# Squaring the clipped state and moving small ScalarE copies in a Runge-Kutta recurrence

**Profiler page.** How to read it: one execution, slowest core, us unless ns; L and a number is a source line. 1 busy time by engine, 2 the same in 40 slices (tenths; PEclk the granted TensorE clock), 3 DMA queues, 4 the chain that set the end, 5 groups by cost and what they waited for, 6 DMA issues and landing times.

```text
span 1649.1 us, 93755 instructions
## 1 busy us (share of the span) xinstructions
PE 1211.1 (73%) x33045; PEld 1035.4 (63%) x33045; DVE 1443.7 (88%) x11685; ACT 1098.1 (67%) x7553; POOL 1024.9 (62%) x3331
## 2 busy tenths in 40 slices
PE   4777777777777777777777777777777777777775
PEld 3666666666666666666666666666666666666665
DVE  7888888888888888888888888888888888888887
ACT  3666666666666666666666666666666666666665
POOL 2666666666666666666666666666666666666664
DMA  1000000000000000000000000000000000000000
GB/s 47 4 16 16 17 12 8 16 16 16 16 4 16 16 17 16 9 11 17 16 16 16 4 16 17 16 17 6 14 16 16 16 16 4 16 16 17 10 5 14
DMA packets 9745, 23.85 MB, mean 14 GB/s; under 512 B 548, under 2 KB 552, under 8 KB 9272
## 3 DMA queue, kind: packets, MB, share of 16 engines
q1 hardware_dynamic: 9272, 17.86, 4.1%
HBM read 9.47 MB, written 8.39 MB: 11 GB/s over the span
## 4 chain that ended last, share of the span: by engine, by line
DVE 67%; ACT 19%; issue 13%; DVEq 0%; DMA 0%; POOL 0%; PE 0%; POOLq 0%
DVE rough L492 14%; ACT t_hilo L302 14%; DVE t_hilo L459 13%; DVE pre L482 12%; DVE tf_ps L474 5%; DVE q_all L454 4%; DVE base_up L465 4%; ACT tf_ps L305 4%; DVE q_raw L500 4%; DVE v L486 3%; DVE y_nat L509 2%; DVE t_lo_top L459 2%; DVE q_ps L500 2%; ACT hd L290 0%; ACT q_m L297 0%
## 5 line engine op out<-in xcount | busy, mean ns | idle before, releaser
L242 PE MATMUL g_ps<-t_hilo,w_lo 128*128 128x16 f16 x12288 | 553.3, 175 | 194.4 <-ACT t_hilo L302 185.2
L302 ACT ACTIVATE t_hilo<-rough 128x32 f16<-128x32 f32 x2048 | 369.7, 226 | 431.5 <-DVE rough L492 414.3
L242 PEld LDWEIGHTS g_ps<-t_hilo,w_lo 128*128 128x128 f16 x12288 | 452.6, 105 | 273.0 <-ACT t_hilo L302 266.1
L247 PE MATMUL g_ps<-t_hilo,w_hi 128*128 128x32 f16 x12288 | 506.4, 189 | 1.8 <-DVE t_lo_top L459 0.9
L247 PEld LDWEIGHTS g_ps<-t_hilo,w_hi 128*128 128x128 f16 x12288 | 410.1, 105 | 20.7 <-DVE t_lo_top L459 2.0
L242 PE MATMUL g_ps_odd<-t_hilo,w_lo 128*128 128x16 f16 x4096 | 252.5, 177 | 217.6 <-ACT t_hilo L302 210.8
L459 DVE CUSTOM_DVE_ANT_1 t_hilo<-tf_ps,t_hilo 128x32 f16<-128x32 f32 x2048 | 308.2, 188 | 101.2 <-ACT tf_ps L305 42.5
L242 PEld LDWEIGHTS g_ps_odd<-t_hilo,w_lo 128*128 128x128 f16 x4096 | 188.8, 106 | 294.3 <-ACT t_hilo L302 294.3
L492 DVE SCALAR_TENSOR_TENSOR rough<-g_ps,pre 128x32 f32<-128x32 f32 x1536 | 253.9, 187 | 10.8 <-issue 1.4
L305 ACT ACTIVATE tf_ps<-q_ps 128x32 f32<-128x32 f32 x1536 | 210.9, 182 | 1.9 <-DVE q_ps L500 1.4
L500 DVE SCALAR_TENSOR_TENSOR q_ps<-g_ps,rough 128x32 f32<-128x32 f32 x1280 | 207.6, 195 | 1.1 <-issue 0.8
(11 more groups left out here) (81 smaller groups left out, 2276.6 us busy)
## 6 DMA issues: line engine op xcount, KB each, us to landing
x_nat<-in_x SPq DMA_DIRECT2D x32, 256.0 KB
out<-y_nat SPq DMA_DIRECT2D x32, 256.0 KB
c_nat<-in_L_cond_coupling SPq DMA_DIRECT2D x1, 1024.0 KB, 5.7
cond_nat<-in_cond SPq DMA_DIRECT2D x1, 32.0 KB, 5.4
bias_nat<-in_L_cond_bias SPq DMA_DIRECT2D x1, 2.0 KB
```

Source lines behind the costliest of these rows:

```text
L242: return pe.matmul(g_ps(n, j // HJ)[:, j % HJ, 1, :], w_lo[:, k, j * P:(j + 1) * P], t_hilo[n % 2][:, k, 0, :], start=(j % HJ == 0 and k = ...
L247: return pe.matmul(g_ps(n, j // HJ)[:, j % HJ, :, :], w_hi[:, k, j * P:(j + 1) * P], t_hilo[n % 2][:, k, :, :], start=False, stop=(k == J ...
L302: act.activation(t_hi(n, h), half(rough, h), ACT.Tanh, scale=one_over_s).then_inc(th_ready[h], 1)
```

**Timings so far.**

- median of 3 runs: 1653.35 us (1652.22 to 1653.44)
- profiled execution: 1651.08 us, span 1649.1 us
- busy: VectorE, TensorE, ScalarE, GpSimd: 1443.7 (88%), 1211.1 (73%), 1098.1 (67%), 1024.9 (62%) us
- the chain that ended last: DVE 67%, ACT 19%, issue 13%, POOL 0%, PE 0%
- granted TensorE clock: 1.0

**Reference program.**

```python
def _derivative(q, p, drive, coupling, bias):
    i_couple = jnp.tanh(q) @ coupling.T
    dq = q - q ** 3 / 3.0 - p + drive + i_couple + bias
    dp = EPSILON * (q + ALPHA - BETA * p)
    return (dq, dp)
...
    dq1, dp1 = _derivative(q, p, drive, coupling, bias)
    dq2, dp2 = _derivative(q + 0.5 * DT * dq1, p + 0.5 * DT * dp1, drive, coupling, bias)
    dq3, dp3 = _derivative(q + 0.5 * DT * dq2, p + 0.5 * DT * dp2, drive, coupling, bias)
    dq4, dp4 = _derivative(q + DT * dq3, p + DT * dp3, drive, coupling, bias)
    q_next = jnp.clip(q + DT / 6.0 * (dq1 + 2 * dq2 + 2 * dq3 + dq4), -CLAMP, CLAMP)
    p_next = jnp.clip(p + DT / 6.0 * (dp1 + 2 * dp2 + 2 * dp3 + dp4), -CLAMP, CLAMP)
...
x = x + q_trace
```

**Modification.** In stage 0 ScalarE squares the clipped state instead of `q_raw`, so the square stands behind the wait for the clip, and the cubic uses (square - 3) times the state, as in the other stages. `pre` of stage 0 then adds GpSimd's `base0`, which was made before too, and VectorE's `base0_up` is gone. The copies `y_q` and `y_r` move from stage 2 to stage 0, and GpSimd's `yi` ahead of `base2`. The copy `q1_v` moves from stage 1 to stage 2 and reads `q1_c` in place of `q_ps`; stage 1's small close waits for `q1_c`, once. The clip waits for the second half alone.

```diff
-                square(q_ps, q_raw)
                 act.wait_ge(q_clipped, step + 1)
+                square(q_ps, q0_of(step))
                 scaled(t["m_q"], q0_of(step), -LAM * MU).then_inc(m_q_ready, 1)
...
                 scaled(t["e_r"], r0, TWICE_R2[0] - 1.0).then_inc(e_r_ready, 1)
+                scaled(t["y_q"], q0_of(step), R_GAIN[1]).then_inc(y_q_ready, 1)
+                scaled(t["y_r"], r0, R_GAIN[0]).then_inc(y_r_ready, 1)
                 if s == 4 and c + 1 < NCH:
                     take_x(c + 1, 0)
...
                 scaled(t["q1_c"], q_ps, 1.0).then_inc(q1_c_ready, 1)
-                scaled(t["q1_v"], q_ps, R_GAIN[2]).then_inc(q1_v_ready, 1)
...
                 square(sq, q_ps)
+                act.wait_ge(q1_c_ready, step + 1)
+                scaled(t["q1_v"], t["q1_c"], R_GAIN[2]).then_inc(q1_v_ready, 1)
                 act.wait_ge(eq_ready, step + 1)
                 scaled(t["z"], t["eq"], THIRD).then_inc(z_ready, 1)
-                scaled(t["y_q"], q0_of(step), R_GAIN[1]).then_inc(y_q_ready, 1)
-                scaled(t["y_r"], r0, R_GAIN[0]).then_inc(y_r_ready, 1)
...
                 pool.tensor_tensor(t["e3"], t["e2"], q0_of(step), ALU.subtract).then_inc(e3_ready, 1)
+                if step + 1 < T:
+                    pool.wait_ge(y_r_ready, m)
+                    add(t["yi"], t["y_q"], t["y_r"], yi_ready)
...
                 if step + 1 < T:
-                    pool.wait_ge(y_r_ready, m)
-                    add(t["yi"], t["y_q"], t["y_r"], yi_ready)
                     pool.wait_ge(yi_ready, m)
...
             def clip_q(step):
-                for h in range(2):
-                    dve.wait_ge(q_ready[h], K * step + 1)
+                dve.wait_ge(q_ready[1], K * step + 1)
...
-            def first_base(step):
-                dve.wait_ge(e0_ready, step + 1)
-                dve.wait_ge(q_clipped, step + 1)
-                dve.scalar_tensor_tensor(t["base0_up"], q0_of(step), 1.0 + H, t["e0"], ALU.mult,
-                                         ALU.add).then_inc(base0_up_ready, 1)
...
-                    ins = dve.scalar_tensor_tensor(a_ps, q_ps, TOP_SQUARE if step else 3.0e38, q0_of(step), ALU.min, ALU.mult)
+                    ins = dve.scalar_tensor_tensor(a_ps, q_ps, -3.0, q0_of(step), ALU.add, ALU.mult)
...
-                dve.wait_ge(base0_up_ready if k == 0 else a_ready, step + 1 if k == 0 else n + 1)
-                on, ready = ((t["base0_up"], base0_up_ready), (t["base1"], base_ready[1]), (t["base2"], base_ready[2]),
+                dve.wait_ge(a_ready, n + 1)
+                on, ready = ((t["base0"], base_ready[0]), (t["base1"], base_ready[1]), (t["base2"], base_ready[2]),
                              (t["base3"], base_ready[3]))[k]
-                dve.wait_ge(a_ready if k == 0 else ready, n + 1 if k == 0 else step + 1)
+                dve.wait_ge(ready, step + 1)
...
-                if k == 1:
-                    dve.wait_ge(q1_v_ready, step + 1)
+                if k == 1 and h == 0:
+                    dve.wait_ge(q1_c_ready, step + 1)
...
-                    if k == 0:
-                        first_base(step)
```

More of the change, by code:

```diff
@@ L13 @@
 DT, EPSILON, ALPHA, BETA, CLAMP = 0.01, 0.08, 0.7, 0.8, 20.0
-TOP_SQUARE = CLAMP * CLAMP
 LO = 2048.0
@@ L125, in build @@
         r_new = sb("r_new", [P, J, B])[:, :, :]
-        names = ("m_r", "e_r", "y_r", "m_q", "y_q", "e0", "e2", "base0", "base0_up", "lz", "base1", "b2", "base2", "e3", "eq",
+        names = ("m_r", "e_r", "y_r", "m_q", "y_q", "e0", "e2", "base0", "lz", "base1", "b2", "base2", "e3", "eq",
                  "yi", "rz", "rv", "q1_m", "q1_v", "q1_c", "v2", "z", "base3")
@@ L159, in build @@
         m_q_ready, y_q_ready, eq_ready = sem("m_q_ready"), sem("y_q_ready"), sem("eq_ready")
-        z_ready, base0_up_ready = sem("z_ready"), sem("base0_up_ready")
+        z_ready = sem("z_ready")
         q1_m_ready, q1_v_ready, q1_c_ready = sem("q1_m_ready"), sem("q1_v_ready"), sem("q1_c_ready")
```

**Forecast.** Bound taken: one chain through VectorE (67%) and ScalarE (19%), TensorE 0%. Terms: 0.14 us in 255 steps, 36 us, less 6 us, about two thirds taken, 20 us; forecast 1633 us, range 1612 to 1657.

**After the run.** Run time went down by 1.2%.

| | before | after |
|---|---|---|
| median | 1653.38 us (1652.22 to 1653.44, 4 runs) | 1632.86 us (1632.49 to 1633.21, 4 runs) |
| ratio | | 0.9877, 95% interval 0.986 to 0.9895 |
| span of the profiled execution | 1649.1 us | 1631.2 us |
| instructions | 93,755 | 92,986 |
| busy VectorE | 1443.7 us | 1408.2 us |

A forecast was written before the change was run, and what follows sets the result against it.

The forecast's parts named there:

- the wait that the clip lost: Clip at the start of stage 0: 0.11 us after the q_raw half against about 0.05 elsewhere; gain given 0.04 us.
- the step that failed: Stage 0: base0_up's 0.19 us goes, the square follows the clip, pre moves from 809.57 to 809.53; 0.04 us gained.
- its sign of a slower kernel: Stage 0 hand-overs of 0.1 us each, and copies delaying stage 1's tanh every step: 0.06 us lost per step, about 1668 us.
- The moved copies: Stage 3: rv no longer last before r_new, 0.04 us on average; stage 1's small close freed from q_ps's third copy, about 0.02.
- a late tanh in 32 steps: Stage 0 with a take_x, one step of eight: copies and later square push the next tanh about 0.2 us, 6 us in all.
- The price of a GpSimd base: Stage 0: GpSimd's base0 ends at 809.45, before pre at 809.53, so it just doesn't bind.
- The cut: Whole kernel: about two thirds of the summed gain taken, 20 us, as several terms are near the trace's resolution.

**Why the prediction came out near the time, and which of its steps missed.**

The forecast was 1633 us and the kernel took 1632.86, but the parts behind it were off in both directions and cancelled: that it came so near is luck.

**The main cause is the wait that the clip lost.** The clip, VectorE's first instruction in a step, waited for both halves of `q_raw` before and waits for the second alone now. With that edit alone the kernel took 1629.92 us against 1652.64, 22.7 us less; with a second wait on a long past event given back to the clip, the rest of the change left in, it took 1655.42. In the trace the clip starts 0.227 us after the last half of `q_raw` instead of 0.296 (medians; in all but two steps of before it lies within 0.012 us of that), and 255 x 0.069 us is 18 us, as much as lies between the two profiled spans (17.9). The prediction had named this gap (0.11 us from the end of the half to the clip, against 0.05 elsewhere) but gave the dropped wait 0.04 us, 10 us in all. That term was half of what it measured, 0.07 us here and 0.08 with the edit alone.

**Stage 0: the step that failed.** ScalarE's square now works on the clipped state, and VectorE's `base0_up` is gone. The prediction let the square follow the clip after a hand-over (from the end of one instruction to the start of the one that waits for it on another engine) of 0.04 us, put `pre` at 0.83 us after the clip's start and counted 0.04 us of gain. In the trace of after the square starts 0.10 us after the clip's end and `pre` stands at 0.917 us, against 0.878 before. With stage 0 put back as it was and the rest of the change left in, the kernel took 1619.68 us: the edit cost 13.2 us where 10 us of gain were counted. The reason is the same as at the clip: beside the new wait for the clip the square kept an older one, for `r_new`, which the clip already implies. With that wait dropped the square started 0.034 us after the clip's end, about what the prediction had assumed, and the kernel took 1618.81 us. The prediction's 0.04 us is what a hand-over with one wait takes (in before `m_q`, ScalarE's copy of the clipped state, with one wait, started 0.035 us after the clip's end); the square has two. Hand-overs of 0.1 us in stage 0 were half of what the prediction had named as its sign of a slower kernel. The one at the square came, and the kernel was faster all the same, by the clip's wait.

**The moved copies: right in kind, too large in size.** The change makes some small ScalarE copies, and a sum of GpSimd that reads two of them, earlier or later than before. `rv`, GpSimd's last sum for the second variable, no longer holds up `r_new` (0.14 us behind its cubic instead of 0.20 on average), and stage 1's first small close (the small part of the product added to the state) starts 0.036 us sooner with the copies moved than with the clip's edit alone. 0.06 us a step, 15 us, was forecast for both; between the kernel with the clip's edit alone and the one that has the copies too lie 10.2 us. In plain steps `pre` of stage 3 comes 0.106 us sooner with the copies (5.417 to 5.311), but the last half of `q_raw` only 0.066 (6.012 to 5.946). The part between seems to be given back to TensorE, which was not the last to arrive before; that is read from the timeline, where TensorE's ends are modelled, and no run tries it. In stage 3 of after its second half ends at 806.60, and `rough` of that half starts at 806.64, 0.14 us after the first, where in before it was 0.11:

```profile
806.23 0.37 PE L246 MATMUL g_ps<-t_hilo,w_hi 128*128 128x32 f16 x8
```

**The take_x steps.** In one step of eight ScalarE also scales drive for later steps (take_x); a late tanh in 32 steps was forecast at 6 us. It is there, 0.11 us in each of 31 steps, 3 us, and it comes with the later square: with stage 0 as before the copies alone cause none.

**The price of a GpSimd base.** That `base0`, GpSimd's sum that `pre` now adds in place of `base0_up`, would not bind held: in after it ends 0.75 us after the clip's start and `pre` starts at 0.917. With the square's older wait dropped it is close: `base0` ends at 807.07 and `pre` starts at 807.18 in that timeline.

**The sum.** The terms came to 30 us and were cut to 20 for caution. Measured apart they are 22.7 us for the clip, 10.2 for the copies and 13.2 lost in stage 0, together 19.7 (20.5 for the change itself, beside its own runs of before). As the three are differences along one row of kernels, that they add up is no check of them. The cut had no reason in the trace; it stood in for a loss that was not seen.

**What to carry to other kernels.**

On a chain of short instructions count the waits of each instruction, and see which of their events comes last: here a second one cost 0.07 to 0.08 us on the clip and 0.07 on the square, even with an event that was microseconds old, over a quarter of the instruction itself. It cost nothing that shows at `pre`, whose added instruction waits for the event that comes first. Where one event implies another, because the same engine makes both in order, wait for the later one alone; and when an edit adds a wait to an instruction, look for an older one that it makes needless. When several edits go in together, run the smallest alone: here it was worth more than all of them together.

**What the runs showed of the hardware.**

A second wait was paid at the clip and at the square, and not at `pre`. From the start of the second `q_raw` half to the clip VectorE took 0.227 us with one wait, 0.296 with two in before, and 0.306 with a second wait some 4 us old (medians); on ScalarE the square started 0.034 us after the clip's end with one wait and 0.100 with two. `pre`, with two waits, started 0.035 us after the end of the cubic that it follows. The instruction counts moved by 256, 256 and 255 with the waits dropped or added at the clip and the square, so each stood in the program as an instruction of its own: an EVENT_SEMAPHORE of 21 ns on VectorE and 17 ns on ScalarE, which the trace has under the source line of the wait. At the clip and the square that line is the wait for the event that comes last, at `pre` the wait for the one that comes first. Among the busy instructions and in the timeline it doesn't show, only as a gap that the profile puts down to nothing.

The Trainium skill, page "Advanced Engine Details and Errata", section "Miscellaneous Facts", "Network/Comms", puts reading a semaphore from the sequencer at 50 to 100 ns on this chip; the 65 to 80 ns seen here for a further wait, where it was paid, lie within that, though no run here shows that it is this reading.
